# Spreading half of a router stage over the expert loop, and new statistics in the closing norm

**Profiler page.** How to read it: one execution, slowest core, us unless ns; L and a number is a source line. 1 busy time by engine, 2 the same in 40 slices (tenths; PEclk the granted TensorE clock), 3 DMA queues, 4 the chain that set the end, 5 groups by cost and what they waited for, 6 DMA issues and landing times.

```text
span 3232.0 us, 31959 instructions; the slowest of 8 cores (3219.5 to 3232.0 us)
## 1 busy us (share of the span) xinstructions
PE 2515.3 (78%) x11570; PEld 1121.9 (35%) x11570; DVE 1186.4 (37%) x2382; ACT 563.2 (17%) x538; POOL 505.4 (16%) x550
## 2 busy tenths in 40 slices
PE   2644554542129999999999999599999999999994
PEld 1221121210114444444444444244444444444442
DVE  5564656565542232222222222322322222222223
ACT  2523516071211001001001001210010010010012
POOL 0000000000002222222222222122222222222220
PEclk9986877776559999999999999799999999999996
DMA  7000000000207778778787876577787768778762
GB/s 164 1 0 1 1 1 1 1 0 0 20 1 66 69 67 80 72 68 77 74 75 67 79 75 66 84 73 68 70 77 74 76 67 79 74 67 85 71 66 65
DMA packets 626057, 179.43 MB, mean 56 GB/s; under 512 B 618608, under 2 KB 619760, under 8 KB 625904
## 3 DMA queue, kind: packets, MB, share of 16 engines
q0 software_dynamic: 621344, 160.55, 52.3%
q1 hardware_dynamic: 4560, 16.84, 1.5%
HBM read 329.48 MB, written 8.39 MB: 105 GB/s over the span
## 4 chain that ended last, share of the span: by engine, by line
PE 70%; DVE 13%; ACT 9%; issue 4%; DMA 2%; DVEq 2%; ACTq 0%; SPq 0%; POOLq 0%
PE py L944 20%; PE pg L856 12%; PE pu L871 12%; PE py L871 10%; PE py L856 10%; ACT tanb L394 6%; DVE uwide L470 3%; DMA wdb<-wd 2%; PE pq L320 2%; PE pq L339 1%; DVE bnb L154 1%; DVEq L62 1%; DVE argb L388 1%; PE psc L403 1%; PE pB L514 1%
## 5 line engine op out<-in xcount | busy, mean ns | idle before, releaser
L944 PE MATMUL py<-hpr,wdb 128*128 128x512 bf16 x3168 | 706.7, 385 | 50.2 <-DVE hpr L893 40.2
L944 PEld LDWEIGHTS py<-hpr,wdb 128*128 128x128 bf16 x3168 | 311.8, 99 | 438.9 <-issue 83.9
L856 PE MATMUL pg<-xm_fm,wgb 128*128 128x512 bf16 x1728 | 395.5, 382 | 3.0 <-DVE cwb L811 3.0
L871 PE MATMUL pu<-xm_fm,wub 128*128 128x512 bf16 x1728 | 390.6, 379 | 0.0
L842 POOL DMA_DIRECT2D wgb<-wg x176 | 156.2, 887 | 1463.2 <-DVE x L577 809.4
L881 ACT ACTIVATE sgb<-pg 128x1024 bf16<-128x1024 f32 x108 | 110.7, 1025 | 1301.9 <-PE pg L856 1301.9
L962 DVE SCALAR_TENSOR_TENSOR yfm<-py,yfm 128x1024 f32<-128x1024 f32 x128 | 156.7, 1225 | 491.1 <-PE py L944 484.1
L871 PE MATMUL py<-xm_fm,wub 128*128 128x512 bf16 x1440 | 325.5, 379 | 0.0
L856 PE MATMUL py<-xm_fm,wgb 128*128 128x512 bf16 x1440 | 325.5, 379 | 0.0
L885 DVE TENSOR_TENSOR t1b<-sgb,pu 128x1024 bf16<-128x1024 bf16 x108 | 131.9, 1221 | 527.3 <-PE pu L871 527.3
L403 PE MATMUL psc<-tanb,vspb 128*16 128x512 bf16 x512 | 154.6, 431 | 188.8 <-ACT tanb L394 188.7
(11 more groups left out here) (127 smaller groups left out, 1319.4 us busy)
## 6 DMA issues: line engine op xcount, KB each, us to landing
wgb<-wg POOLq DMA_DIRECT2D x176, 256.0 KB, 5.0
wub<-wu POOLq DMA_DIRECT2D x176, 256.0 KB, 5.3
wdb<-wd POOLq DMA_DIRECT2D x128, 352.0 KB, 6.7
x<-x SPq DMA_DIRECT2D x4, 2048.0 KB, 26.6
out<-osc SPq DMA_DIRECT2D x16, 512.0 KB, 2.6
wgb<-wgs POOLq DMA_DIRECT2D x22, 256.0 KB, 5.0
wub<-wus POOLq DMA_DIRECT2D x22, 256.0 KB, 5.2
wdb<-wds POOLq DMA_DIRECT2D x16, 352.0 KB, 6.4
```

The costliest lines, as they stand in the source:

```text
L856: last = e.matmul(gb[:, gg * 512:(gg + 1) * 512], wgb[sl][:, c * 128:(c + 1) * 128], xm_fm[:, c * T + tof + gg * 512: c * T + tof + (gg + ...
L871: last = e.matmul(ub[:, gg * 512:(gg + 1) * 512], wub[sl][:, c * 128:(c + 1) * 128], xm_fm[:, c * T + tof + gg * 512: c * T + tof + (gg + ...
L944: last = e.matmul(pbank[pyn][:, gg * 512:(gg + 1) * 512], wdb[sl][:, ic * 128:(ic + 1) * 128], hpr[:, ic * TH + gg * 512: ic * TH + (gg + ...
```

**Starting point.**

- time, median of 3 runs: 3233.13 us
- time of the profiled execution: 3233.57 us
- its span, slowest core: 3232.0 us
- spans of the 8 cores: 3219.5 to 3232.0 us
- TensorE matmul busy: 2515.3 us (78%)
- VectorE busy: 1186.4 us (37%)
- ScalarE busy: 563.2 us (17%)
- chain that ended last: TensorE 70%, VectorE 13%, ScalarE 9%, issue 4%, DMA 2%
- L962, `yfm<-py,yfm`, mean of 128: 1225 ns

**Reference program.**

```python
xf = layernorm(x)                                  # norm 3
scores = softmax(xf @ w_router.T)                  # 8 experts
topk_w, topk_idx = top_k(scores, 2)
topk_w = topk_w / (topk_w.sum(-1) + 1e-20)
cw = (one_hot(topk_idx, 8) * topk_w[..., None]).sum(1)
g = einsum('th,ehi->tei', xf, wg)                  # i = 1408
u = einsum('th,ehi->tei', xf, wu)
eo = einsum('tei,eih->teh', silu(g) * u, wd)
y = einsum('te,teh->th', cw, eo)
y = y + silu(xf @ wg_s) * (xf @ wu_s) @ wd_s       # shared expert
out = x + layernorm(y)                             # norm 4
```

**Modification.** Norm 3 and the router become a list of 19 small functions for each half of the tokens: the statistics of 8 tiles with their square root, 8 tiles, and two groups of a router matmul with 4 weight steps. The first half's list runs before the experts. The second half's list runs in the first pass over the experts, one function after down groups 2, 4 and 6 of each expert. Matmuls and weight scaling wait for their own half. In norm 4 the two ScalarE passes with their sums and the arithmetic behind them become `bn_stats` and `bn_aggr` on VectorE, and the normalisation reads PSUM.

```diff
-            for tau in range(TT):
-                ev_v3 = ln_stats(
...
+            def ln3_router_thunks(hf):
+                lo = hf * NTB
+                th_list = []
+                th_list.append(lambda: emit_ln3_stats(lo, lo + NTB, hf))
+                for tau in range(lo, lo + NTB):
+                    th_list.append(lambda tau=tau: emit_ln3_tile(tau, hf))
+                for g in range(lo // 4, (lo + NTB) // 4):
+                    th_list.append(lambda g=g: emit_router_mm(g))
+                    for j in range(4):
+                        th_list.append(lambda g=g, j=j: emit_router_cw(g, j, hf))
+                return th_list
...
+            for th_fn in ln3_router_thunks(0):
+                th_fn()
+            moe_pump = iter(ln3_router_thunks(1))
+
             for th in range(2):
                 tof = th * TH
                 ev_y = [None] * HC
+                if th == 1:
+                    for th_fn in moe_pump:
+                        th_fn()
...
                         evg = P.add("tensor", gmm,
-                                    waits=[evlg_, ev_xm, free_ev[gn]], inc="t")
+                                    waits=[evlg_, ev_xm_h[th], free_ev[gn]],
+                                    inc="t")
...
+                        if th == 0 and c in (2, 4, 6):
+                            th_fn = next(moe_pump, None)
+                            if th_fn is not None:
+                                th_fn()
...
-                    evs1 = P.add("scalar", lambda e, ob=ob, zi=zi, po=po:
-                                 e.activation(
-                        ytv[zi][:], ob[:, 0:H], AF.Identity,
-                        accum_out=agg2[:, po: po + 1]),
-                        waits=[ev_yt, ytv_chain[0]], inc="s")
-                    evs2 = P.add("scalar", lambda e, ob=ob, zi=zi, po=po:
-                                 e.activation(
-                        osc[zi][:], ob[:, 0:H], AF.Square,
-                        accum_out=agg2[:, po + 1: po + 2]),
-                        waits=[evs1] + ev_out_dma[-2:-1], inc="s")
-                    free_ev[obk] = evs2
...
+                    for gi in range((H + 511) // 512):
+                        s0_ = gi * 512
+                        wdt = min(512, H - s0_)
+                        P.add("vector", lambda e, gi=gi, s0_=s0_, wdt=wdt, ob=ob,
+                              blk=blk: e.bn_stats(
+                            bnb[:, (blk % 2) * 12 + gi * 6:
+                                (blk % 2) * 12 + (gi + 1) * 6],
+                            ob[:, s0_: s0_ + wdt]),
+                            waits=[ev_yt])
+                        P.drain("vector")
+                    P.add("vector", lambda e, po=po, blk=blk: e.bn_aggr(
+                        agg2[:, po: po + 2],
+                        bnb[:, (blk % 2) * 12: (blk % 2) * 12 + 6 * nst]))
...
-                    evz = P.add("vector", lambda e, zi=zi, po=po: e.tensor_scalar(
-                        ytv[zi][:], ytv[zi][:], agg2[:, po: po + 1],
+                    zi = blk % 2
+                    evz = P.add("vector", lambda e, zi=zi, po=po, ob=ob:
+                                e.tensor_scalar(
+                        ytv[zi][:], ob[:, 0:H], agg2[:, po: po + 1],
                         agg2[:, po + 3: po + 4], op0=A.subtract, op1=A.mult),
-                        waits=[ev_a4], inc="v")
+                        waits=[ev_a4, ytv_chain[0]], inc="v")
+                    free_ev[obk] = evz
```

More of the change, by code:

```diff
@@ L654, in build_program, with emit_ln3_stats, emit_ln3_tile @@
             xmt_chain = [None]
-            ev_v3 = None
-            for tau in range(TT):
-                ev_v3 = ln_stats(
[L659 to L662, removed]
+            free_ev = {"pg": None, "pu": None, "py0": None, "py1": None}
+            pbank = {"pg": pg, "pu": pu, "py0": py[0], "py1": py[1]}
+            ev_xm_h = [None, None]
+            ev_cw_h = [None, None]
             ev_pu_free0 = None
             xmt_free = [None, None]
-            for tau in range(TT):
+            ln3_state = {"v3": None, "a3": [None, None]}
+            def emit_ln3_stats(lo, hi, hf):
+                for tau in range(lo, hi):
+                    ln3_state["v3"] = ln_stats(
+                        lambda e, s0, wdt, tau=tau:
+                        x2[:, tau * H + s0: tau * H + s0 + wdt],
+                        "m3", "v3", tau, [ev_x2[tau]])
+                ln3_state["a3"][hf] = rstd_batch(
+                    "m3", "v3", "r3", "a3", lo, hi, [ln3_state["v3"]])
+            def emit_ln3_tile(tau, hf):
+                nonlocal ev_pu_free0
                 xi = tau % 2
@@ L670, in build_program @@
                     scale=stat["r3"][:, tau:tau + 1]),
-                    waits=[ev_a3, xmt_chain[0]] + bar, inc="s")
+                    waits=[ln3_state["a3"][hf], xmt_chain[0]] + bar, inc="s")
                 def xtr(e, xi=xi):
@@ L679, in xtr @@
                     return last
-                evt = P.add("tensor", xtr, waits=[evx, ev_idb, ev_pu_free0],
+                evt = P.add("tensor", xtr,
+                            waits=[evx, ev_idb, ev_pu_free0, free_ev["pu"]],
                             inc="t")
@@ L686, in build_program, with emit_router_mm @@
                     waits=[evt] + bar, inc="v")
+                free_ev["pu"] = ev_pu_free0
                 xmt_chain[0] = ev_pu_free0
[L688 to L693, removed]
+                ev_xm_h[hf] = ev_pu_free0
+            rt_state = {"lgs_free": None, "cwt": None, "s_smx2": None,
+                        "s_cwl": None}
+            def emit_router_mm(g):
                 def lmm(e, g=g):
@@ L701, in lmm @@
                     return last
-                evl = P.add("tensor", lmm, waits=[ev_wrt, ev_xm, ev_lgs_free],
-                            inc="t")
+                hf = (g * 512) // TH
+                evl = P.add("tensor", lmm,
+                            waits=[ev_wrt, ev_xm_h[hf], rt_state["lgs_free"],
+                                   free_ev["pg"]], inc="t")
                 evlg = P.add("vector", lambda e: e.tensor_copy(
                     lgs[0:E, :], pg[0:E, 0:512]), waits=[evl], inc="v")
+                free_ev["pg"] = evlg
                 P.drain("vector")
-                ev_s_cwl = None
                 def rtr(e):
@@ L715, in rtr @@
                     return last
-                evt = P.add("tensor", rtr, waits=[evlg, ev_cwt], inc="t")
-                ev_lgs_free = evt
+                evt = P.add("tensor", rtr,
+                            waits=[evlg, rt_state["cwt"], free_ev["pu"]],
+                            inc="t")
+                rt_state["lgs_free"] = evt
                 evc = P.add("vector", lambda e: e.tensor_copy(
-                    cwl[:], pu[:, 0:4 * E]), waits=[evt, ev_s_cwl], inc="v")
-                ev_cwt = evc
+                    cwl[:], pu[:, 0:4 * E]), waits=[evt, rt_state["s_cwl"]],
+                    inc="v")
@@ L721, in build_program @@
+                free_ev["pu"] = evc
+                rt_state["cwt"] = evc
                 P.drain("vector")
[L722 to L761, removed]
@@ L762, in build_program, with emit_router_cw @@
-            ev_cw_done = ev_cwt
+            def emit_router_cw(g, j, hf):
+                tau = g * 4 + j
+                P.add("vector", lambda e, j=j: e.reduce_max(
+                    smx[:, 0:1], cwl[:, j * E:(j + 1) * E], axis=AX),
+                    waits=[rt_state["cwt"]])
+                P.drain("vector")
+                evn = P.add("vector", lambda e: e.tensor_scalar(
+                    smx[:, 1:2], smx[:, 0:1], -1.0, None, op0=A.mult),
+                    waits=[rt_state["s_smx2"]], inc="v")
+                eve = P.add("scalar", lambda e, j=j: e.activation(
+                    prb[:], cwl[:, j * E:(j + 1) * E], AF.Exp, bias=smx[:, 1:2],
+                    accum_out=smx[:, 2:3]), waits=[evn], inc="s")
+                rt_state["s_cwl"] = eve
+                rt_state["s_smx2"] = eve
+                P.add("vector", lambda e: e.reciprocal(
+                    smx[:, 3:4], smx[:, 2:3]), waits=[eve])
+                P.drain("vector")
+                P.add("vector", lambda e: e.tensor_scalar(
+                    prb[:], prb[:], smx[:, 3:4], None, op0=A.mult))
+                P.drain("vector")
+                P.add("vector", lambda e: e.max(out=m8b[:], in_=prb[:]))
+                P.drain("vector")
+                P.add("vector", lambda e: e.tensor_scalar(
+                    kpb[:], prb[:], m8b[:, 1:2], None, op0=A.is_ge))
+                P.drain("vector")
+                P.add("vector", lambda e: e.tensor_tensor(
+                    kpb[:], kpb[:], prb[:], op=A.mult))
+                P.drain("vector")
+                P.add("vector", lambda e: e.tensor_tensor(
+                    smx[:, 4:5], m8b[:, 0:1], m8b[:, 1:2], op=A.add))
+                P.drain("vector")
+                P.add("vector", lambda e: e.tensor_scalar(
```

(33 more changed lines are left out.)

**Predicted.** TensorE was taken to limit the expert loops and mostly idle in the serial stretch before them. Terms: -76 - 19 + 26 = -69 us, giving 3164 us, with 3142 to 3190 in 8 of 10 cases.

**Outcome.** Faster: a run takes 2.0% less time than it did.

The changed kernel takes 3167.99 us (median; before 3233.04 us in the same rounds): a ratio of 0.9799, 95% interval 0.9788 to 0.981, or 65 us less. It is faster beyond its uncertainty, by close to 2%; whether by more than 2%, to which the prediction gave 0.58, the interval leaves open. Some executions of every kernel fall into a slower state, and the medians of this document count them; the fast executions alone give 3167.96 us here, 3232.84 before, and at most 1.3 us less in the experiments.

The account below looks back on a forecast made before the run.

Parts of the forecast that it names:

- more than 2%: Whole kernel: faster by over 2% was given 0.58, within 2% 0.40, slower 0.02.
- The term for the serial stage: Norm 3 and router ahead of the experts, 158 us: halving it less its fixed parts removes about 76 us.
- The cost inside the expert loop: Second half's pieces between down projections: about 12 us of TensorE work and a 14 us stall, together 26 us.
- A stall of some 14 us in the first expert: Eight tiles' statistics with square root, about 20 us on VectorE, hold the accumulation; TensorE stalls some 14 us.
- the inserted transposes and router matmuls: Between down projections in the expert loop: they cost TensorE about 12 us, an estimate.
- The router's weight steps: Router's later pieces in the expert loop: under 5 us each, hidden behind the double-buffered accumulators.
- The norm at the end of each pass: Norm 4, serial, 6.71 us a block: 5.5 us a block after the change, 19 us less over 16 blocks.
- the subtraction: In each norm 4 block, now reading PSUM: about 1.2 us instead of 0.81.
- The way in which it could have ended slower: Inserted pieces hold VectorE and weight transfers 20 us in each of seven experts, giving back 140 us: 3280 us; slower: 0.02.

**Why the prediction was right.**

**What the time went down by.** The forecast was 69 us less, 3164 us; 65 us less was measured, 3168 us. The main cause is the one it named: half of a serial stage, in which TensorE mostly idled, now runs under matmuls that fill TensorE anyway. With both halves' work put ahead of the experts again, and all else of the change kept, the kernel took 3225.32 us instead of 3167.99: 57 of the 65 us hang on that place alone. In the two traces, the serial stage fell from 158.13 to 81.99 us on the slowest core, and by as much on the other seven.

**The term for the serial stage** was to be 76 us, half of the stage less what doesn't halve. It was 76.1. It came out so closely because the stage is a chain in which each step waits for the one before: its time is a sum of steps and halves with the number of tiles. With both lists ahead of the experts, the two halves took 82.0 and 83.5 us one behind the other.

**The cost inside the expert loop** was to be 26 us. The first pass over the experts grew by 23.2 us on the slowest core and by 25.8 in the mean of the eight. Two parts came as named, somewhat smaller, and a third had not been named:
- A stall of some 14 us in the first expert was forecast, since 20 us of statistics and square root stand in one block in front of the sums that free TensorE's two accumulators of the down groups. The trace has one wait of 13.4 us. With the block broken into eight pieces it was gone, and the kernel took 3154.14 us, 13.9 less.
- For the inserted transposes and router matmuls TensorE was to pay about 12 us. It paid about 10.5: eight tiles at 0.45 us, but 1.01 for the first at the low clock (4.2), twice 1.83 and 0.38 for the router (4.4), and 1.9 us of waits for the copy between the two.
- Not in the sum was the clock: after the stall it stood at half (1.2 GHz), and the next two groups took 11.51 instead of 9.50 us, 2.0 more. So 13.4 + 10.5 + 2.0 makes 25.9. That this meets the forecast so closely is luck: the clock, which it left out, made up for two terms that were 2 us too large. On the slowest core the waits for the down projections' weights also fell, from 5.5 to 3.0 us, which leaves 23.4; on core 0, which waits for no weights in either profile, the pass grew by 25.1.
- The router's weight steps were to hide behind the double-buffered sums. They did, though one of them took 5.5 us and not under 5: no wait of TensorE in this pass names them.

The transposes show how the chain has to be read. They wait in TensorE's queue behind a down group, for a tile that ScalarE can only scale when VectorE's statistics are through. Here a piece of 1 us in the queue of the busiest engine held all that stood behind it for 13.4 us, until its own input was there. The Trainium skill (Perfetto Trace Analysis, Optimizing Scalar/DVE Operations) says that where VectorE isn't saturated but causes bubbles on another engine, breaking up its instructions can help. Here no instruction was broken up, only a block of them in VectorE's queue; for that the runs agree: 3167.99 to 3154.14 us, with the same instructions.

**The norm at the end of each pass** was to give 19 us and gave 16.7 in the traces; with the old norm 4 put back alone, the kernel took 3182.44 us, 14.5 more. The direction was right, the size of one step was not: the subtraction was priced at about 1.2 us, like VectorE's additions from PSUM at 1,225 ns, and took 1.34; over 16 blocks that is 2.2 us, nearly all of what was missing. From SBUF it had taken 0.81. That is the price of dropping the pass that copied the tile out of PSUM, and it is well below the two ScalarE passes of 1.12 us that went. The Trainium skill (VectorE: DVE Perf Modes, Why PSUM operands drop a tier) has fp32 operands in PSUM at the simple rate, since the faster mode needs both read ports of SBUF; the step from 0.81 to 1.34 us agrees. A block went from 6.71 to 5.66 us, where 5.5 was forecast.

**What made up the rest.** The attention ahead of the change, which it doesn't touch, took 3.1 us longer on the slowest core in the profile after, and the second pass 1.4 us. Neither was forecast. The first is scatter: in the profile after, the eight cores reach that point between 811.99 and 820.39 us, in the mean at 816.12, before at 816.25. The second pass grew by about as much in the mean of the cores too, and its cause stays open.

**The way in which it could have ended slower** was that the inserted pieces hold VectorE and the weight transfers 20 us in each of seven experts. Only the first expert showed such a hold (133.9 us to the next one's down groups, before 117.1). The step after that, with three tiles inserted, took 120.3 us; between the same two experts before it was 120.2. The waits for weights did not grow.

**What to carry to other kernels.**

A serial stage of small steps can be moved under a stage that one engine bounds, and then costs that engine little more than its own instructions, if each piece is shorter than the slack that double buffering leaves. Here the slack was two down groups of 4.75 us: with the block in eight pieces, the pieces (the longest some 5 us) cost 2.3 us of waits for sums in all, and the first pass took 10.7 us more than before the change in the mean of the cores, near what the inserted transposes and router matmuls take; one block of 20 us cost a stall of 13.4 us and the clock behind it. Pieces between 6 and 20 us were not tried. So cut the list by the longest block on any engine, and not by what belongs together; and price the block by what stands behind it in the same engine's queue.

**What the runs showed of the hardware.**

A single stall of 13.4 us in a loop that ran at 2.4 GHz brought TensorE's granted clock down to 0.50, and what followed took longer: the first transposes 1.01 instead of 0.45 us, and the two down groups behind them 11.51 instead of 9.50, 2.6 us more together. With the old norm 4 put back, behind the same stall, the two groups took 10.36 us, so 1.4 more together; why the two differ, no run shows. So the stall in this loop cost more than its own length, by 11 to 19%.

The statistics of a 128x512 tile took 0.70 us on VectorE from PSUM and 0.69 from SBUF, while the subtraction and multiplication of a 128x1024 fp32 tile took 1.34 us from PSUM and 0.81 from SBUF.
